# The order of TensorE's work within a group of heads: maxima transposes and PV products in one block

**Profile.** The page is one execution under the profiler, slowest core; times in us unless marked ns, Lnnn a source line. Parts: engine busy times, 40 slices in busy tenths (PEclk is TensorE's granted clock), DMA queues, the critical chain, the costliest instruction groups (busy, mean ns, idle before and its releaser), DMA issues.

```text
span 253.1 us, 5643 instructions
## 1 busy us (share of the span) xinstructions
PE 225.8 (89%) x1602; PEld 123.5 (49%) x1602; DVE 213.7 (84%) x780; ACT 143.9 (57%) x255; POOL 113.0 (45%) x206
## 2 busy tenths in 40 slices
PE   0799559699879989999999999999999999999994
PEld 0666545647533323534453445345434533459663
DVE  5799999989899978999979999889999798827811
ACT  2174207052525946877757778758677688680540
POOL 3456645454357664546514533344345185803000
PEclk9999959979995979999999999999999999999999
DMA  7532200079982122433413311330230004200511
GB/s 204 161 126 84 85 0 0 0 249 150 184 293 74 60 60 58 135 66 65 159 36 64 62 52 16 64 62 19 47 64 0 2 4 156 97 0 3 166 41 41
DMA packets 20494, 20.31 MB, mean 80 GB/s; under 512 B 1526, under 2 KB 19324, under 8 KB 20476
## 3 DMA queue, kind: packets, MB, share of 16 engines
q1 hardware_dynamic: 19648, 19.57, 29.6%
q10 hardware_dynamic: 828, 0.53, 0.7%
HBM read 12.52 MB, written 7.37 MB: 79 GB/s over the span
## 4 chain that ended last, share of the span: by engine, by line
PE 67%; DVE 20%; DMA 5%; issue 3%; ACT 2%; SPq 1%; DVEq 0%
PE PS L881 17%; PE PS L830 15%; PE PS L858 14%; PE PS L784 6%; PE PS L766 6%; DVE PS L1110 5%; DVE xn L1019 5%; DVE w2e L1056 3%; DMA x_sb<-in_L_attn_x 2%; PE PS L867 2%; PE PS L906 2%; DMA kb<-k_rows 2%; DVE stats L1002 2%; DVE w1e L1046 1%; DMA k_rows<-kp 1%
## 5 line engine op out<-in xcount | busy, mean ns | idle before, releaser
L1110 DVE CUSTOM_DVE_ANT_0 PS<-PS,causal 128x512 f32<-128x512 f32 (+3 forms) x256 | 117.0, 523 | 8.7 <-PE PS L830 7.0
L676 ACT ACTIVATE PT<-PS 128x512 f32<-128x512 f32 x160 | 86.8, 592 | 25.7 <-PE PS L858 25.3
L564 POOL TENSOR_SCALAR_AFFINE_SELECT PT<-PT 128x512 f32<-128x512 f32 x64 | 39.9, 638 | 63.2 <-ACT PT L676 63.2
L830 PE MATMUL PS<-kb,qb 96*128 96x512 bf16 (+3 forms) x256 | 62.8, 313 | 4.4 <-DVE nmax L1110 3.5
L858 PE MATMUL PS<-qb,kb 128*128 128x512 bf16 (+3 forms) x256 | 61.4, 305 | 0.9 <-ACT PT L676 0.8
L881 PE MATMUL PS<-PT,v_st 128*32 128x128 f32 (+3 forms) x512 | 45.9, 449 | 0.0
L830 PEld LDWEIGHTS PS<-kb,qb 96*128 96x128 bf16 x256 | 20.2, 99 | 42.5 <-DVE nmax L1110 24.5
L1110 DVE DVE_READ_ACCUMULATOR2_ANT nmax<- 128x1 f32 x256 | 35.6, 139 | 0.0
L1019 DVE TENSOR_SCALAR xn<-x_sb,mv,rstd 128x128 f32<-128x128 f32 x48 | 29.5, 831 | 3.6 <-POOL rstd L483 3.5
L784 PEld LDWEIGHTS PS<-w2e,hT 128*128 128x128 f32 x256 | 30.8, 196 | 3.2 <-ACT hT L635 1.5
L784 PE MATMUL PS<-w2e,hT 128*128 128x128 f32 x256 | 31.5, 280 | 0.3 <-DVE x_sb L1069 0.3
(11 more groups left out here) (84 smaller groups left out, 208.2 us busy)
## 6 DMA issues: line engine op xcount, KB each, us to landing
even_bc<-even_rows SPq DMA_DIRECT2D x8, 512.0 KB, 3.6
qb<-q_rows SPq DMA_DIRECT2D x16, 192.0 KB, 3.5
kb<-k_rows SPq DMA_DIRECT2D x16, 192.0 KB, 3.9
q_rows<-qp SPq DMA_DIRECT2D x4, 384.0 KB, 2.9
k_rows<-kp SPq DMA_DIRECT2D x4, 384.0 KB, 3.2
x_sb<-in_L_attn_x SPq DMA_DIRECT2D x4, 256.0 KB, 5.5
q_rows<-qp SPq DMA_DIRECT2D x4, 256.0 KB, 3.2
k_rows<-kp SPq DMA_DIRECT2D x4, 256.0 KB, 3.2
```

Source lines behind the costliest of these rows:

```text
L564: pool.affine_select(out=part, in_=part, compare_op=ALU.is_ge, fill=0.0, base=0, pattern=[[0, 4], [1, P]], channel_multiplier=-1).then_inc ...
L676: act.activation(PT[:, j % 2, c * 512:(c + 1) * 512], e_bank(j, c), ACT.Exp).then_inc(exp_done, 1)
L830: return pe.matmul(dst, qb[0:MAXROW, j, hh, i * P:w], kb[0:MAXROW, j, hh, 0:w])
L1110: return dve.tensor_tensor_reduce(out=src, in0=src, in1=causal[:, T - src.shape[1]:T], scale=-1.0, scalar=-NEG, op0=ALU.add, op1=ALU.min, ...
```

**Starting point.**

| what | before |
|---|---|
| time, median of 3 (lowest to highest) | 256.13 us (253.81 to 256.94) |
| span of the profiled execution | 253.1 us |
| TensorE matmul busy | 225.8 us (89%) |
| VectorE busy | 213.7 us (84%) |
| ScalarE busy | 143.9 us (57%) |
| GpSimd busy | 113.0 us (45%) |
| L1110, maxima on VectorE | x256, 117.0 us |
| L676, exponentials on ScalarE | x160, 86.8 us |
| L830, scores on TensorE | x256, 62.8 us |
| L858, E on TensorE | x256, 61.4 us |
| L881, PV products on TensorE | x512, 45.9 us |

**Reference program.**

```python
x = x + 0.5 * ffn(layernorm(x), W1, b1, W2, b2, scale)
x = x + attn(layernorm(x), w_attn, b_attn, w_proj, b_proj)
x = x + 0.5 * ffn(layernorm(x), W1, b1, W2, b2, scale)
# attn
q, k, v = heads(split(x @ w_attn + b_attn))
a = softmax(where(causal, q @ k.T / sqrt(8), -inf))
y = concat(a @ v) @ w_proj + b_proj
# ffn: two matmuls with gelu between, each weight with an added
# per-batch product of rows of x, times scale
```

**Modification.** The three orders are rewritten. M now stands after E3 in all of them, with V0 to V3 right behind it; YT follows V3, and PROJ stands between E5 and S6. The transposes, products, chunk sizes and buffers are the same. The banks of the ring and the waits that depend on the order are worked out from the new strings.

```diff
-        EVEN = "S0 E0 S1 E1 V0 S2 E2 S3 E3 M S4 E4 S5 E5 V1 S6 E6 S7 E7 V2 V3 S8 E8 S9 E9"
-        ODD = "S0 E0 S1 E1 Y S2 E2 S3 E3 V0 S4 E4 M S5 E5 V1 S6 E6 S7 E7 V2 V3 S8 E8 S9 E9"
-        LAST = "S0 E0 S1 E1 Y S2 E2 S3 E3 V0 S4 E4 M S5 E5 V1 YT S6 E6 V2 PROJ S7 E7 V3 S8 E8 S9 E9"
+        EVEN = "S0 E0 S1 E1 S2 E2 S3 E3 M V0 V1 V2 V3 S4 E4 S5 E5 S6 E6 S7 E7 S8 E8 S9 E9"
+        ODD = "S0 E0 S1 E1 Y S2 E2 S3 E3 M V0 V1 V2 V3 S4 E4 S5 E5 S6 E6 S7 E7 S8 E8 S9 E9"
+        LAST = "S0 E0 S1 E1 Y S2 E2 S3 E3 M V0 V1 V2 V3 YT S4 E4 S5 E5 PROJ S6 E6 S7 E7 S8 E8 S9 E9"
```

**Effect.** The edit cost 7.4% of the run time.

| kernel | time, median (lowest to highest) | ratio to the kernel before, 95% interval |
|---|---|---|
| before | 255.56 us (253.81 to 256.94, 4 runs) | 1 |
| after | 273.52 us (272.29 to 274.45, 4 runs) | 1.0739 (1.0683 to 1.0795) |

The change made the kernel 18.0 us slower. The profiled execution after took 274.45 us, with a span of 272.7 us.

The account below looks back on a forecast made before the run. VectorE, almost in step with TensorE, was taken to bound steady attention: +0.95 us in 13 groups, or +12 us, less 2 us for other waits, is +10 on 256.1; predicted 266 us, 257 to 276 in 8 of 10 cases.

Parts of the forecast that it names:

- The main cause: Steady attention: PV products gathered into one block of 2.5 us, during which no scores are made and VectorE is starved.
- 13 steps at 0.95 us: Steady attention: 1.45 us of VectorE waiting a group where 0.5 stood, +0.95 in 13 groups, or +12 us.
- The wait in a step without the transposes of y: EVEN step: VectorE out of scores at 137.0, new work at 138.9, about 1.9 us idle.
- The wait in the other steps: ODD or LAST step: normalisation and two banks cover 2.1 of 3.1 us, leaving VectorE 1.0 us idle.
- The 0.5 us a step that was taken to stand already: Kernel before: VectorE waited for scores 6.1 us in 110 us, about 0.5 us in each of some 13 groups.
- The 2 us taken off for waits elsewhere: Waits elsewhere: longer runs of scores remove some, so 2 us come off +12, leaving +10 us.
- The pipeline's last groups change little: Drained pipeline: first and last groups have less to lose or are changed little; no size given.
- The strongest way to the other side: TensorE's PV/score switches set the pace; two blocks fewer save 0.3 to 0.5 us a group, about 250 us; faster by over 2%: 0.10.
- ScalarE as a rival: Steady attention: the prediction said only that ScalarE has more slack than VectorE and TensorE; no size or chance given.

**Why the prediction had the direction right and the loss too small.**

**The main cause, forecast and shown.** The change put the four PV products of each step into one block behind the transposes of the maxima (M), and during it VectorE, which takes the maxima of the scores, runs out of score banks. Its waits for scores rose from 6.1 to 23.8 us, 17.7 of the 19.6 us by which the span of the profiled execution grew. With the PV products spread over the step as before, and the other moves of the change kept, the kernel took 256.3 us instead of 273.5, so about 17 of the 18 us belong to the gathering. With the unsplit block moved near the end of the step, before the ninth of the ten score chunks, it took 263.2 us, and VectorE's waits fell by 10.6 us (1.8 of them from a block at half clock, see below) for 10.4 us of time.

The prediction added the loss up as 13 steps at 0.95 us, that is 1.45 us of waiting where 0.5 stood, less 2 us that other waits would give back: +10 us. Measured were +18 us. Its steps one by one:

**The wait in a step without the transposes of y (EVEN, forecast 1.9 us)** measured 1.79 to 1.94 us at full clock. Both of its halves were right: M waits for GpSimd's split of the maxima (TensorE stood 0.82 us for it), and the PV block, which stands behind it, then takes 2.3 us. With the block put ahead of M the kernel took 264.6 us, 9.0 us less. About 7 of these are seen in steady attention, where the wait in an EVEN step fell from 1.94 to 1.08 us.

**The wait in the other steps (forecast 1.0 us)** was too small. In ODD steps, which have the transposes of y, it was 1.16 to 1.29 us: in the one read closely, M began 0.18 us after the maximum that it was taken to start at, and VectorE's remaining work covered 1.98 us where 2.1 were forecast; the 3.1 us from M to the next scores were right. In LAST steps it was 1.63 to 1.77 us. There the transposes before the projection stand between the block and the next scores; they last 0.66 us, and the prediction had left them out, though they were in the diff.

**The 0.5 us a step that was taken to stand already** is too high for steady attention. It came from 6.1 us over 13 steps, but the 13 waits were not one a step. Four steady steps of the kernel before wait 1.1 us in all, and the longest single wait, 1.44 us at 93.76 us, ends a stretch at low granted clock, 0.64 of full speed:

```profile
92.00:94.00 2.00, 2.00 (x15) 0.41 (x8) 0.56 (x3) 0.12 (x1) 1.80 (x3) 0.64 0.01 3
```

(The stretch and its length, busy time of TensorE, its weight loads, VectorE, ScalarE and GpSimd, then the granted clock.) In four steady steps the waits rose from 1.1 to 6.9 us, 5.8 us where the prediction had 3.8: 1.1 us of the difference is in the waits after, mostly of the LAST step, and 0.9 us in those before.

**The 2 us taken off for waits elsewhere** did not come. VectorE's wait for the projection in a LAST step grew from 0.99 to 1.39 us. TensorE now stood 1.22 us for ScalarE's copy of yT ahead of the projection, but that does not set the size: with the PV products spread again it stood only 0.44 us there and VectorE's wait was 1.39 us too. Common to both kernels is the projection's earlier place, one score chunk ahead of its old one.

**The clock was no term of the sum.** In the profiled execution after, two blocks ran with the granted clock at half of full speed, 1.2 instead of 2.4 GHz. The windows of 2 us around the first of them (columns as above):

```profile
154.00:156.00 2.00, 1.32 (x6) 0.42 (x6) 2.00 (x12) 1.84 (x5) 1.81 (x3) 1.00 0.25 54
156.00:158.00 2.00, 1.09 (x4) 0.11 (x2) 2.00 (x9) 1.54 (x3) 0.77 (x4) 1.00 0.81 147
158.00:160.00 2.00, 1.80 (x12) 0.93 (x16) 1.17 (x4) 0.59 (x1) 0.90 (x3) 0.55 0.00 0
160.00:162.00 2.00, 2.00 (x23) 1.35 (x19) 0.00 (x0) 0.00 (x0) 0.00 (x0) 0.60 0.02 6
162.00:164.00 2.00, 2.00 (x27) 1.32 (x20) 1.08 (x5) 1.01 (x3) 0.00 (x0) 1.00 0.00 0
```

TensorE had been busy for 1.32 and 1.09 us of the 2 us windows before, and the clock fell as the block began: PV took 3.82 instead of 2.32 us, and VectorE waited 3.75 instead of 1.94 us. That is 1.8 us of the 17.7. The second such block, at 220.6 us, took 3.52 us in the stretch where the attention runs out. In the four other orders that were tried the clock stayed full from 90 us on. The four executions of the kernel after had mean clocks of 0.950, 0.955, 0.966 and 0.967 and took 274.45, 273.11, 272.29 and 273.94 us. They lie within 2.2 us and do not follow the clock strictly, so it decides on little of the 18 us; how much is not shown.

**"The pipeline's last groups change little"** was off too. From the last transposes of y in full attention to the last of all, the kernel before took 221.40 - 192.50 = 28.9 us and the one after 241.01 - 206.45 = 34.6 us. In that stretch lie the last LAST step, the second slow block, and one wait of 0.95 us of a PV product for GpSimd's mask; their shares were only read from the trace.

**The strongest way to the other side** was that TensorE's switches between PV and scores set the pace, so that fewer of them save time (about 250 us). It was wrong: with the block cut in two, one more switch, the kernel took 267.9 us, 5.6 less than with one block. The gathering did shorten PV, from 1.06 + 0.85 + 0.86 = 2.77 us in pieces to 2.32 us, but the time did not follow. TensorE's busy share before, 34.32 of 34.44 us in four steady steps, hides that it had time to spare. The Trainium skill warns in "Perfetto Trace Analysis", section "Identifying the Most-Contended Engine", that the matmul busy share does not tell how near TensorE is to its peak; the trace agrees, since its weight loads for the scores waited 16.7 us for VectorE between 90 and 200 us of the kernel before.

**ScalarE as a rival** (it had no E chunk for over 2 us in each block) can cost time only where TensorE or another engine then waits for it. The E products on TensorE, in the page before and in the page after:

```profile
L858 PE MATMUL PS<-qb,kb 128*128 128x512 bf16 (+3 forms) x256 | 61.4, 305 | 0.9 <-ACT PT L676 0.8
L858 PE MATMUL PS<-qb,kb 128*128 128x128 bf16 (+3 forms) x241 | 55.9, 300 | 2.8 <-ACT PT L676 2.4
```

TensorE's wait for ScalarE there grew from 0.8 to 2.4 us in the whole program, so ScalarE is not the main cause. That it has some small share was not tested by itself.

**What to carry to other kernels.**

Where one engine runs close to full behind a small ring of buffers, the order of its feeder is the schedule: compare each stretch in which the feeder makes nothing for it with the work that it holds at that point, not with the ring's full size. Keep such stretches shorter than that work, or put them where enough is held. Here the same PV products left the kernel 1.5 us slower than before when they were spread (the other moves of the change included), 8 us slower as one block near the end of the step, and 18 us slower as one block behind the transposes of the maxima. In the EVEN steps read here VectorE held 2.0 us of work when the block began near the end of the step, and 0.9 us behind those transposes. In an engine that works in order, do not let a piece that must wait for another engine stand ahead of long work that is ready: with the block ahead of the transposes, at the same place in the step, VectorE held 2.0 us as well and the kernel took 9 us less.

**What the runs showed of the hardware that was not expected.**

The granted clock of TensorE fell from full to half in the middle of steady attention, as a PV block began, in one of six like steps (EVEN) in the profiled execution after, and once more where the attention runs out. In three others of the six TensorE had waited for GpSimd's split as well, 0.81 to 0.82 us, against 0.95 us in the slow one, and kept the full clock. In one of them it was busy for 1.71 and 1.02 us of the 2 us stretches from 177 and 179 us, before its block began at 181.15 us, so these rows do not say why the clock fell in one and not in the other. Under it the block took 3.82 instead of 2.32 us.
